# Local attention layers: q's inverse norm applied in the mask pass, and four steps reordered

## The diff under test

The inverse norm of q is no longer multiplied into q by GpSimd. The scores are made from the raw rotated q, with the sign of q's scale turned, and VectorE's pass that masks the scores and takes their extreme multiplies each row by q's inverse norm, in place of the constant -1. The masking value becomes +1e25, added ahead of that factor. The clip of the norms becomes a maximum over a stored pair. GpSimd takes the two powers separately, and its wait for the normalising goes. On TensorE the projection of v goes behind the two turns; on ScalarE the two evictions of turned k and q go ahead of the high part of h. On VectorE the low part of the outputs goes ahead of the first maxima, and the residual behind the last normalising.

```diff
@@ -27,6 +27,7 @@
 KE = E // P
 EPS = 1e-5
 NEG = -3e38
+BARRED = 1e25
 
 HC, DC = 16, 16
 UNITS = B * HC
@@ -959,7 +960,7 @@
     mask_even = tensor(ctx, "mask_even", [P, 2, 2, P], BF16)
     mask_odd = tensor(ctx, "mask_odd", [P, 2, P], BF16)
     minus_half = tensor(ctx, "l_minus_half", [P, 2 * HL])
-    tiny = tensor(ctx, "l_tiny", [P, 2 * HL])
+    norm2 = tensor(ctx, "l_norm2", [P, 2 * HL, 2])
 
 
     hin = [plain.take(E) for _ in range(2)]
@@ -973,7 +974,8 @@
     prob_t = [plain.take(2, 2, P) for _ in range(PAIRS)]
     keys = plain.take(PAIRS, 2, P)
     queries = plain.take(PAIRS, P)
-    norm2, rnorm = plain.take(2 * HL), plain.take(2 * HL)
+    clipped, k_inverse = plain.take(2 * HL), plain.take(HL)
+    q_inverse = [plain.take(HL) for _ in range(2)]
     minus_max, row_sum, row_inv = plain.take(HL), plain.take(HL), plain.take(HL)
     values = tensor(ctx, "l_values", [P, 2, HL, DL])
     ht = [rounded.take(2, KE, P) for _ in range(2)]
@@ -1008,12 +1010,12 @@
 
     const_made, masks_made, weights_hi, weights_split, trig_in, trig_scaled = sems(
         "const_made masks_made weights_hi weights_split trig_in trig_scaled")
-    layer_stored, f_counted = sems("layer_stored f_counted")
+    layer_stored, f_counted, q_negated = sems("layer_stored f_counted q_negated")
 
     h_turned, h_hi, h_lo, k_made, q_made, v_made, v_kept = sems("h_turned h_hi h_lo k_made q_made v_made v_kept")
 
-    sq_ready, crossed_ready, norm_sum, norm_ready, r_ready, added, u_ready = sems(
-        "sq_ready crossed_ready norm_sum norm_ready r_ready added u_ready")
+    sq_ready, crossed_ready, norm_sum, norm_ready, k_inverted, q_inverted, added, u_ready = sems(
+        "sq_ready crossed_ready norm_sum norm_ready k_inverted q_inverted added u_ready")
 
     k_turned, q_turned, k_kept, q_kept = sems("k_turned q_turned k_kept q_kept")
 
@@ -1066,11 +1068,11 @@
             pool.memset(own_mask[:], 0.0).then_inc(const_made, 1)
             pool.memset(before_mask[:], 0.0).then_inc(const_made, 1)
             pool.memset(minus_half[:], -0.5).then_inc(const_made, 1)
-            pool.memset(tiny[:], 1e-24).then_inc(const_made, 1)
+            pool.memset(norm2[:, :, 1:2], 1e-24).then_inc(const_made, 1)
             pool.wait_ge(const_made, 4)
-            pool.affine_select(out=own_mask[:], in_=own_mask[:], compare_op=ALU.is_ge, fill=NEG, base=0,
+            pool.affine_select(out=own_mask[:], in_=own_mask[:], compare_op=ALU.is_ge, fill=BARRED, base=0,
                                pattern=[[-1, P]], channel_multiplier=1).then_inc(const_made, 1)
-            pool.affine_select(out=before_mask[:], in_=before_mask[:], compare_op=ALU.is_ge, fill=NEG, base=0,
+            pool.affine_select(out=before_mask[:], in_=before_mask[:], compare_op=ALU.is_ge, fill=BARRED, base=0,
                                pattern=[[1, P]], channel_multiplier=-1).then_inc(const_made, 1)
 
             def window(l, i, j):
@@ -1082,14 +1084,12 @@
                         pool.wait_ge(k_turned if s else q_turned, t)
                     pool.tensor_tensor(side(unit, s), straight[:, s], crossed[:, s], ALU.add).then_inc(added, 1)
                 pool.wait_ge(norm_ready, t + 1)
-                pool.tensor_tensor(rnorm, norm2, minus_half[:], ALU.pow).then_inc(r_ready, 1)
-                pool.wait_ge(added, 2 * t + 2)
-                pool.wait_ge(r_ready, t + 1)
-                if not is_window(i, j, 0, 1):
-                    pool.wait_ge(p_ready, PAIRS * t)
-                for s in (1, 0):
-                    pool.tensor_tensor(side(unit, s), side(unit, s), side(rnorm, s).unsqueeze(2).broadcast_to([P, HL, DL]),
-                                       ALU.mult).then_inc(u_ready, 1)
+                pool.tensor_tensor(k_inverse, side(clipped, 1), side(minus_half, 1), ALU.pow).then_inc(k_inverted, 1)
+                pool.wait_ge(added, 2 * t + 1)
+                pool.wait_ge(k_inverted, t + 1)
+                pool.tensor_tensor(side(unit, 1), side(unit, 1), k_inverse.unsqueeze(2).broadcast_to([P, HL, DL]),
+                                   ALU.mult).then_inc(u_ready, 1)
+                pool.tensor_tensor(q_inverse[j], side(clipped, 0), side(minus_half, 0), ALU.pow).then_inc(q_inverted, 1)
 
             def inverse_deviation(l, i, j):
                 t = CHUNKS * l + 2 * i + j
@@ -1282,7 +1282,10 @@
             def turn_side(l, i, j, s):
 
                 t = WINDOWS * l + 2 * i + j
-                pe.wait_ge(u_ready, 2 * t + 2 - s)
+                if s:
+                    pe.wait_ge(u_ready, t + 1)
+                else:
+                    pe.wait_ge(added, 2 * t + 2)
                 if not is_first(i, j):
                     pe.wait_ge(pt_kept, PAIRS * (t - 1) + 2 - s)
                 for p in range(PAIRS):
@@ -1344,9 +1347,9 @@
                          PAIRS).then_inc(y_made, 1)
 
             def step(l, i, j, before=True, next2=True, next3=True):
-                project_v(l, i, j)
                 turn_side(l, i, j, 1)
                 turn_side(l, i, j, 0)
+                project_v(l, i, j)
                 if before:
                     for p in range(PAIRS):
                         weighted(l, *away(i, j, -1), p)
@@ -1519,10 +1522,10 @@
                 act.activation(heads[:, HI].rearrange("p f n -> p (f n)"), ps_o[:], ACT.Copy).then_inc(o_hi, 1)
 
             def step(l, i, j, before=True, next2=True):
+                keep_keys(l, i, j)
+                keep_queries(l, i, j)
                 if next2:
                     project(l, *away(i, j, 2))
-                keep_keys(l, i, j)
-                keep_queries(l, i, j)
                 if before:
                     outputs_hi(l, *away(i, j, -1))
                 keep_values(l, i, j)
@@ -1634,11 +1637,11 @@
                 t = WINDOWS * l + 2 * i + j
                 dve.wait_ge(sq_ready, 2 * t + 2 - s)
                 if not is_first(i, j):
-                    dve.wait_ge(r_ready, t)
-                dve.tensor_reduce(side(norm2, s), side(square, s), AX.X, ALU.add).then_inc(norm_sum, 1)
+                    dve.wait_ge(k_inverted if s else q_inverted, t)
+                dve.tensor_reduce(norm2[:, s * HL:(s + 1) * HL, 0], side(square, s), AX.X, ALU.add).then_inc(norm_sum, 1)
                 if s == 0:
                     dve.wait_ge(norm_sum, 2 * t + 2)
-                    dve.tensor_tensor(norm2, norm2, tiny[:], ALU.max).then_inc(norm_ready, 1)
+                    dve.tensor_reduce(clipped, norm2[:], AX.X, ALU.max).then_inc(norm_ready, 1)
 
             def rotate(l, i, j, s):
 
@@ -1661,13 +1664,14 @@
 
                 t = WINDOWS * l + 2 * i + j
                 mask = (mask_odd[:] if j else mask_even[:, 1 if i % 4 else 0]).rearrange("p s n -> p (s n)")
+                dve.wait_ge(q_inverted, t + 1)
                 dve.wait_ge(s_made, 2 * t + p // 2 + 1)
                 if not is_first(i, j):
                     dve.wait_ge(pt_made, PAIRS * (t - 1) + p + 1)
                 dve.sem_inc(s_seen, 1)
                 for h2 in range(2):
                     h = 2 * p + h2
-                    ins = dve.tensor_tensor_reduce(prob[p][:, h2, :], score_half(p, h2), mask, -1.0, -NEG,
+                    ins = dve.tensor_tensor_reduce(prob[p][:, h2, :], score_half(p, h2), mask, q_inverse[j][:, h:h + 1], -NEG,
                                                    ALU.add, ALU.min, minus_max[:, h:h + 1])
                 ins.then_inc(max_ready, 1)
 
@@ -1698,18 +1702,18 @@
                 t = WINDOWS * l + 2 * i + j
                 if next2:
                     project(l, *away(i, j, 2))
-                maxima(l, i, j, 0)
                 if before:
                     outputs_lo(l, *away(i, j, -1))
+                maxima(l, i, j, 0)
                 maxima(l, i, j, 1)
                 maxima(l, i, j, 2)
                 normalise(t, 0)
                 maxima(l, i, j, 3)
                 normalise(t, 1)
+                normalise(t, 2)
+                normalise(t, 3)
                 if before:
                     add_residual(l, *away(i, j, -1))
-                normalise(t, 2)
-                normalise(t, 3)
                 if next2:
                     for s in (1, 0):
                         rotate(l, *away(i, j, 2), s)
@@ -1777,7 +1781,7 @@
 
 
             dve.wait_ge(const_made, 6)
-            dve.memset(mask_even[:, 0, 1, :], NEG).then_inc(masks_made, 1)
+            dve.memset(mask_even[:, 0, 1, :], BARRED).then_inc(masks_made, 1)
             for g in range(2):
                 dve.tensor_copy(mask_even[:, g, 0, :], own_mask[:])
             dve.tensor_copy(mask_even[:, 1, 1, :], before_mask[:])
@@ -1790,6 +1794,8 @@
             for l in range(DEPTH):
                 dve.wait_ge(weights_in, (QKV_IN + MLP_IN) * l + QKV_IN)
                 split_weights(l, 0, ((wqkv_s, KE, 3 * INNER), (wo_s, PAIRS, E)))
+                dve.tensor_scalar(scale_t[:, 0:2, :], scale_t[:, 0:2, :], -1.0, None, ALU.mult).then_inc(q_negated, 1)
```

(1 more changed line is left out.)

## The computation

```python
h = shift_token(x)
q, k, v = split(h @ wqkv)                 # 8 heads of 64
q = q / clip(norm(q), 1e-12) * q_scale    # the same for k
k = k / clip(norm(k), 1e-12) * k_scale
q, k = rotary_xpos(q, k)
sim = 8 * q @ k.T                         # window of 128 queries, 256 keys: the window before and its own
sim = where(mask, -max, sim)
o = softmax(sim) @ v
x = x + o @ wo
```

## Where the time went without the edit

| | before |
|---|---|
| median of 3 runs | 2016.17 us (2015.35 to 2030.79) |
| the profiled execution's own time | 2017.51 us |
| its span | 2015.7 us |
| PE busy | 1796.6 us, 89% |
| DVE busy | 1481.0 us, 73% |
| ACT busy | 1178.1 us, 58% |
| POOL busy | 855.2 us, 42% |
| mean granted TensorE clock | 0.956 of full speed |

### One profiled run, no edit

One profiled execution on the slowest core, in us unless ns is written; L12 is line 12 of the kernel. 1 busy time (PEld: TensorE's weight loads), 2 busy tenths in 40 slices (PEclk: granted clock), 3 DMA queues, 4 the chain that ended last, 5 costly groups with the idle time before them and its releaser, 6 DMA issues.

```text
span 2015.7 us, 42248 instructions
## 1 busy us (share of the span) xinstructions
PE 1796.6 (89%) x14144; PEld 1358.8 (67%) x14144; DVE 1481.0 (73%) x4478; ACT 1178.1 (58%) x2748; POOL 855.2 (42%) x863
## 2 busy tenths in 40 slices
PE   6659999999948999999986999689999999779998
PEld 5544444444426777777765888567777777668888
DVE  5448999999917888888864555388888888656553
ACT  3215888888845677677672333267677677623332
POOL 2001333333315545545533444155555555336454
PEclk9876999999979999999997999899999999989999
DMA  5752333333221110110002221210110110033330
GB/s 166 237 183 75 67 70 75 74 74 73 53 75 54 32 33 26 31 33 27 28 20 97 63 63 53 78 31 25 33 33 25 33 33 23 21 107 91 96 95 32
DMA packets 120925, 127.82 MB, mean 63 GB/s; under 512 B 13588, under 2 KB 104488, under 8 KB 120632
## 3 DMA queue, kind: packets, MB, share of 16 engines
q1 hardware_dynamic: 120760, 125.72, 21.6%
HBM read 83.12 MB, written 42.49 MB: 62 GB/s over the span
## 4 chain that ended last, share of the span: by engine, by line
PE 36%; DVE 26%; issue 5%; ACT 2%; DMA 1%; POOL 1%; DVEq 0%; SPq 0%; ACTq 0%; POOLq 0%
DVE plain L1670 9%; PE l_ps_k L403 8%; PE l_ps_s L1420 6%; PE l_ps_o L1332 6%; DVE plain L1680 5%; PE l_ps_s L1309 4%; PE l_ps_o L403 3%; PE l_ps_h L403 3%; PE l_ps_s L1290 3%; DVE plain L1734 2%; DVE plain L1657 2%; DVE rounded L1686 2%; DVE plain L1653 2%; PE l_ps_q L403 1%; DVE plain L1676 1%
## 5 line engine op out<-in xcount | busy, mean ns | idle before, releaser
L813 ACT ACTIVATE prob<-ps_t 128x512 f32<-128x512 f32 x576 | 313.2, 598 | 68.5 <-PE ps_t L737 63.4
L1502 ACT ACTIVATE plain<-plain 128x256 f32<-128x256 f32 x512 | 254.8, 499 | 76.0 <-DVE plain L1670 75.9
L1091 POOL TENSOR_TENSOR plain<-plain 128x512 f32<-128x512 f32 x128 | 130.9, 1043 | 299.5 <-DVE plain L1680 299.0
L403 PE MATMUL l_ps_k<-wqkv_s,rounded 128*128 128x512 f32 x768 | 216.7, 418 | 35.4 <-DVE plain L1657 24.1
L874 DVE CUSTOM_DVE_ANT_0 ps_s<-ps_s,causal 128x512 f32<-128x512 f32 (+3 forms) x512 | 235.1, 522 | 8.8 <-PE ps_s L698 5.7
L1083 POOL TENSOR_TENSOR plain<-plain 128x512 f32<-128x512 f32 x128 | 160.0, 1273 | 143.8 <-PE l_ps_s L1290 92.6
L595 POOL TENSOR_SCALAR_AFFINE_SELECT prob<-prob 128x256 f32<-128x256 f32 x256 | 99.5, 407 | 285.3 <-ACT prob L813 285.3
L403 PEld LDWEIGHTS l_ps_k<-wqkv_s,rounded 128*128 128x128 f32 x768 | 136.8, 191 | 94.4 <-DVE plain L1657 38.6
L763 PE MATMUL ps_o<-prob,vs 128*32 128x256 f32 (+1 forms) x2816 | 189.5, 359 | 2.8 <-issue 1.0
L1085 POOL TENSOR_TENSOR plain<-plain,l_minus_half 128x16 f32<-128x16 f32 x64 | 186.4, 2913 | 0.2
L880 DVE TENSOR_REDUCE minus_far<-ps_s 128x1 f32<-128x512 f32 x256 | 162.0, 685 | 20.3 <-PE ps_s L698 17.2
(11 more groups left out here) (145 smaller groups left out, 3788.3 us busy)
## 6 DMA issues: line engine op xcount, KB each, us to landing
q_parts<-shared SPq DMA_DIRECT2D x32, 256.0 KB
k_parts<-shared SPq DMA_DIRECT2D x32, 256.0 KB
qs<-q_parts SPq DMA_DIRECT2D x64, 128.0 KB, 2.9
ks<-k_parts SPq DMA_DIRECT2D x64, 128.0 KB, 3.1
plain<-layer_in SPq DMA_DIRECT2D x128, 64.0 KB, 1.9
plain<-layer_in SPq DMA_DIRECT2D x64, 128.0 KB, 2.2
layer_mid<-plain SPq DMA_DIRECT2D x64, 128.0 KB, 1.7
plain<-layer_mid SPq DMA_DIRECT2D x32, 256.0 KB, 5.3
```

Source lines behind the costliest of these rows:

```text
L403: mm = pe.matmul(out, stationary(a, f), moving(b, f), start=n == 0, stop=n == len(steps) - 1)
L813: act.activation(buffer_of(j, n)[:, h], ps_t[:, bank_of("tile", n, h)], ACT.Exp).then_inc(p_ready, 1)
L1502: ins = act.activation(prob[p][:, h2, :], prob[p][:, h2, :], ACT.Exp, bias=minus_max[:, h:h + 1], scale=-1.0, accum_out=row_sum[:, h:h + 1])
```

## Timing with the edit

The kernel now needs 3.1% less time.

| | before | after |
|---|---|---|
| median | 2016.31 us (2015.35 to 2030.79) | 1954.14 us (1945.84 to 1957.30) |
| ratio to before | | 0.9691, 95% interval 0.9656 to 0.9726 |
| span of the profiled execution | 2015.7 us | 1949.8 us |
| PE, DVE, ACT, POOL busy | 1796.6, 1481.0, 1178.1, 855.2 us | 1767.2, 1456.5, 1172.3, 817.0 us |
| granted TensorE clock, mean | 0.956 | 0.957 |

The kernel is 62 us faster. From the first score of layer 1 to the last of layer 2 it takes 1069.9 us instead of 1130.1, so 60.2 us come from there, and that stretch holds the 64 windows and the first layer's MLP. A window takes 12.79 us instead of 13.73 (mean distance of the evictions of the outputs, the same within 0.02 us in both layers), and 62 steps of 0.94 us are 58 us.

The account below looks back on a forecast made before the run. The prediction took a ring of VectorE's and TensorE's legs as the bound: 0.60 + 0.39 - 0.10 = 0.89 us a window, capped at 0.85 over 60 windows, 51 us; 2016 - 51 = 1965 us, between 1948 and 1998.

Parts of the forecast that it names:

- the ring: Local layers, 13.73 us a window: VectorE's leg, first mask pass to k's rotation end, 7.95 us, then TensorE's leg, 5.78 us.
- 0.39 us from TensorE's filled wait: TensorE, between transposes of h and v's projection: turns put first fill the wait for k's rotation, 0.39 us a window.
- 0.60 us from the outputs' low part, less 0.10: VectorE: moving the low part from between mask passes into idle time saves 0.60 us a window, with 0.1 given back.
- GpSimd's dropped multiply and wait had slack: GpSimd: losing q's multiply and its wait was claimed to have slack; no time counted.
- Nothing for the residual: VectorE, residual behind the normalising: helps only the last two transposes of probabilities, which the exponentials pace; counted as nothing.
- The clip's 1.13 us lie in VectorE's idle time: VectorE: the clip loses a 1.13 us instruction, but in idle time; no gain in the sum.
- TensorE without gaps as a cap: Local layers: TensorE, then nearly without gaps, caps the gain; 0.85 us a window taken instead of the summed 0.89.
- GpSimd beside the normalising as the way to a slower kernel: k's multiply and two powers stretch VectorE's passes, 0.77 us in two a window: net +0.7, about 2058 us; slower chance 0.07.

## Review

### Why the prediction was right in its total, and where its terms were not

The main cause of the gain: TensorE makes the two turns of k and q, 0.88 us, beside VectorE's rotation of the next window's k instead of behind it. With v's projection alone put back ahead of the turns, the kernel took 2007.14 us, ratio 0.9982 to the kernel before, where the whole change has 0.9691: 0.87 of the 0.94 us a window were gone. The order needs the other half of the change: with q's norm put back on GpSimd behind its old wait, and the four reorderings kept, the kernel took 2005.95 us, ratio 0.9951, since the turns then waited for two multiplies of 1.04 us each that began only after the last normalising. What the order of ScalarE's evictions is worth stays open, since it was not undone alone; in the changed kernel's trace they end at 880.75, and the scores that read them begin at 883.11.

- **That the ring consists of a VectorE leg and a TensorE leg, joined at the end of k's rotation:** right. 7.95 and 5.78 us before, 7.90 and 4.90 after.
- **0.39 us from TensorE's filled wait:** too small, as TensorE's leg fell by 0.88 us. The prediction read the gap in the old order, but the turns fill that of the new one. With the residual moved behind the last normalising, k's rotation ends 1.60 us after that normalising instead of 1.27, and with v put back ahead of the turns TensorE waited 0.72 us for it. The other 0.16 us were hidden in the listed length of the transposes of h just ahead: they are listed with 0.38 us, but in the changed kernel the turns begin 0.22 us after their start (878.52 and 878.74).
- **0.60 us from the outputs' low part, less 0.10:** the size of this term was right, 0.50 us a window when it alone was put back, but the reason for the 0.10 was mostly another. The low part delays the first mask pass by only some 0.03 us (1.36 us after the first score, against 1.33 with it put back); some 0.08 us are ScalarE's exponentials, which hold the last normalising in the changed kernel. And the prediction left out the price of q's inverse norm in the mask pass: 479 ns instead of 419, eight times a window. VectorE's leg fell by 0.05 us, not by 0.5. With a constant in the factor's place, in a kernel that leaves out q's normalisation, a window took 12.67 us instead of 12.79, so the factor costs 0.12 us net; waits for the exponentials take up the rest.
- **That GpSimd's dropped multiply and wait had slack, and so count for nothing:** this step failed. Slack was there only while the turns stood behind v: in the kernel before, the multiplies ended at 918.75 and the turns began at 919.36. In the new order the multiplies release the turns, and both parts matter: with the wait and the multiply back a window took 13.71 us, with q's multiply alone back 13.14, with neither 12.67 (q's normalisation left out), all three with a constant in the mask pass; with the change it took 12.79.
- **Nothing for the residual, because the exponentials pace the last transposes:** this missed too. Put back alone between the normalisings it costs 0.14 us a window. The exponentials do hold the last normalising, but by some 0.08 us only; with the residual in its old place the turns come later, and v starts 0.29 us after the rotation instead of 0.05.
- **The clip's 1.13 us lie in VectorE's idle time:** consistent, though the clip was not undone alone. It now takes 0.18 us, and VectorE still idles ahead of the low part, 1.29 us a window.
- **TensorE without gaps as a cap:** not shown to be one. It is busy 199.99 of 200 us in the windows of layer 2 at a granted clock of 1.00, against 191.79 before, and the kernel with the constant factor still had shorter windows. TensorE also still waits: in the changed kernel its weight loads stand still for 0.22 us until the last normalising is done (878.03). The Trainium skill, Perfetto Trace Analysis, section Identifying the Most-Contended Engine, says that matmul busy time is a poor measure of how near TensorE is to its limit; this trace agrees, as TensorE's weight loads took 167.6 of those 200 us, and 169.3 with the constant factor.
- **GpSimd beside the normalising as the way to a slower kernel:** the effect exists but the changed kernel avoids it. The prediction put 0.77 us on each of two passes, from a clip that its row shows only beside GpSimd's add. With q's multiply on GpSimd and no wait, two normalisings took 1.51 us instead of 0.62, so 0.89 us more for both, in one of a window's four pairs. In the changed kernel GpSimd's one multiply ends at 885.56 and the first normalising starts at 887.09. The Trainium skill, SBUF — State Buffer, section Who interferes with whom, says that VectorE and GpSimd share a port pair as an exclusive lock, which `tensor_scalar` in its two-port modes needs and an operation with at most one SBUF input outside them does not. The runs agree: beside the same multiply the mask pass, whose scores come from PSUM, stayed at 0.42 us. One observation does not fit a lock held for all of GpSimd's instruction: a power on GpSimd ran across two normalising passes that kept their 0.62 us (last section).

So the forecast of 1965 us stood near the measured 1954 because two errors nearly cancelled: 0.50 us expected from VectorE's leg came to 0.05, and 0.39 us expected from TensorE's leg came to 0.88. That they met was luck.

### What to carry to other kernels

When one engine waits at a join, price a reordering by the gap as the new order leaves it, and not as the old trace lists it. The old gap was 0.39 us; the residual's move added 0.33, the listed end of the work ahead hid 0.16, and so all 0.88 us of the turns fitted. Then ask what the moved work itself waits for, since a wait that had slack in the old order (GpSimd's, here) can cancel the whole gain. A constant that becomes a per-row operand has a price per instruction; count it in every pass.

### What the runs showed of the hardware

- The mask pass with a per-row factor took 479 ns and with a constant 419, with all else equal: 60 ns an instruction, for the same 128x256 elements.
- GpSimd's power took 2.91 us for 16 elements a partition and 1.64 us for 8, so by an estimate from the two about 0.16 us an element, while its multiply of 512 elements took 1.04 us.
- A power on GpSimd did not hold VectorE's normalising as a multiply did. In the kernel with v ahead of the turns each window's second power, by its listed span, runs across the first normalising, whose two passes keep their 0.62 us (no normalising pass there took over 366 ns):

```profile
1503.49 1.64 POOL L1092 TENSOR_TENSOR plain<-plain,l_minus_half 128x8 f32<-128x8 f32 x1
...
1504.33 0.62 DVE L1684 TENSOR_SCALAR plain<-plain 128x256 f32<-128x256 f32 x2
```
